# Causal attention of layer 1: scores computed by queries and again by keys, from bf16 stacks filled by DMA

**Profiler page.** One profiled execution on the slowest core, in us unless ns is written; L12 is line 12 of the kernel. 1 busy time (PEld: TensorE's weight loads), 2 busy tenths in 40 slices (PEclk: granted clock), 3 DMA queues, 4 the chain that ended last, 5 costly groups with the idle time before them and its releaser, 6 DMA issues.

```text
span 343.2 us, 5274 instructions; the slowest of 8 cores (340.5 to 343.2 us)
## 1 busy us (share of the span) xinstructions
PE 307.3 (90%) x1957; PEld 195.0 (57%) x1957; DVE 185.1 (54%) x394; ACT 169.2 (49%) x347; POOL 65.0 (19%) x85
## 2 busy tenths in 40 slices
PE   6898799999988799899998899988897897899887
PEld 2477688455453345564665668734454457546685
DVE  0744573575674767767685197249332118624452
ACT  1555543556434757666675455536742552233412
POOL 1552298006699000000000000000000017000000
PEclk9999999999999989999999999999999999899999
DMA  7995000000000000000000370000000000000000
GB/s 160 310 323 208 1 3 1 0 2 0 0 0 1 2 0 3 0 2 2 2 1 3 97 292 2 2 0 1 2 0 0 0 2 0 3 0 2 0 2 8
DMA packets 2329, 12.31 MB, mean 36 GB/s; under 512 B 512, under 2 KB 640, under 8 KB 1920
## 3 DMA queue, kind: packets, MB, share of 16 engines
q1 hardware_dynamic: 2304, 11.98, 11.0%
HBM read 11.91 MB, written 0.07 MB: 35 GB/s over the span
## 4 chain that ended last, share of the span: by engine, by line
PE 51%; issue 23%; DVE 12%; ACT 5%; POOL 4%; DMA 3%; SPq 1%; POOLq 0%; DVEq 0%; ACTq 0%
PE psum L778 5%; PE psum L1348 5%; PE psum L1329 3%; PE psum L1228 3%; PE psum L714 3%; PE psum L983 3%; PE psum L1409 3%; POOL big L1105 3%; DMA w_sb<-in_weights 3%; PE psum L727 2%; PE psum L221 2%; PE psum L1332 2%; PE psum L233 2%; PE psum L2067 2%; POOL big L1118 2%
## 5 line engine op out<-in xcount | busy, mean ns | idle before, releaser
L221 PE MATMUL psum<-ident 128*128 128x512 bf16 x192 | 51.0, 382 | 0.0
L1470 DVE TENSOR_REDUCE negmax<-psum 128x1 f32<-128x384 f32 (+3 forms) x48 | 28.6, 597 | 12.5 <-PE psum L1332 12.3
L983 PE MATMUL psum<-x_pad,w_sb 128*128 128x512 f32 x64 | 29.3, 598 | 0.5 <-DVE big L1055 0.5
L1437 ACT ACTIVATE expd<-psum,negmax 128x384 f32<-128x384 f32 (+3 forms) x41 | 21.1, 540 | 14.7 <-DVE negmax L1470 14.5
L221 PEld LDWEIGHTS psum<-ident 128*128 128x128 bf16 x192 | 18.6, 99 | 15.8 <-issue 1.1
L1775 POOL MEMSET big<- 128x4 f32 x1 | 0.1, 104 | 114.2 <-DVE x_pad L282 114.2
L778 PE MATMUL psum<-vals,probT 128*128 128x27 f32 (+7 forms) x148 | 20.5, 276 | 0.0
L824 DVE TENSOR_REDUCE smax<-psum 128x4 f32<-128x308 f32 x28 | 13.2, 472 | 12.4 <-PE psum L714 12.4
L778 PEld LDWEIGHTS psum<-vals,probT 128*128 128x128 f32 (+1 forms) x148 | 18.4, 191 | 2.1 <-issue 2.0
L714 PE MATMUL psum<-kheads,qT 128*128 128x308 f32 (+1 forms) x72 | 19.1, 383 | 0.3
L1105 POOL TENSOR_TENSOR big<-big 128x512 f32<-128x512 f32 x10 | 14.4, 1456 | 24.8 <-DVE big L1082 24.8
(11 more groups left out here) (383 smaller groups left out, 648.8 us busy)
## 6 DMA issues: line engine op xcount, KB each, us to landing
w_sb<-in_weights SPq DMA_DIRECT2D x1, 3264.0 KB, 11.6
w_sb<-in_weights SPq DMA_DIRECT2D x1, 2048.0 KB, 18.2
w_sb<-in_weights SPq DMA_DIRECT2D x1, 1104.0 KB, 21.5
w_sb<-in_weights SPq DMA_DIRECT2D x1, 896.0 KB, 9.5
w_sb<-in_weights SPq DMA_DIRECT2D x1, 832.0 KB, 23.0
w_sb<-in_weights SPq DMA_DIRECT2D x1, 720.0 KB, 24.0
w_sb<-in_weights SPq DMA_DIRECT2D x1, 704.0 KB, 11.4
ints_sb<-in_ints SPq DMA_DIRECT2D x1, 512.0 KB, 11.8
```

What stands on the lines that cost most here:

```text
L221: nc.tensor.matmul(bank[b].rearrange("p (n c) -> p n c", n=4), ident16[:, :], ident16[:, :].unsqueeze(1).broadcast_to([P, 4, P]), start=Tr ...
L983: nc.tensor.matmul(bank[n], w("l0f_w1", 512 * e + P * blk, 512 * e + P * blk + P), x_all, start=True, stop=True)\
L1437: ins = nc.scalar.activation(l1a_exp[u % 3][:, keys * n:keys * n + keys], bank[u % 3][:, keys * n:keys * n + keys], ACT.Exp, bias=negmax[u ...
L1470: nc.vector.tensor_reduce(negmax[u % 3][:, 0:nh], bank[u % 3][:, 0:nh * keys].rearrange("p (h k) -> p h k", h=nh), X, ALU.max, negate=True ...
```

**Timings so far.**

| what | value |
|---|---|
| median time (3 runs) | 346.91 us (346.46 to 347.0) |
| profiled execution, span of its slowest core (core 6) | 343.2 us |
| spans of the 8 cores | 340.5 to 343.2 us |
| busy in the span: TensorE, VectorE, ScalarE, GpSimd | 307.3, 185.1, 169.2, 65.0 us |
| attention block of layer 1 on that core: first projection to first matmul of the next block | 107.6 to 194.0 us |
| first and last maximum (VectorE) | 120.1, 183.7 us |
| landing of the 256 KB load of x after its issue | 2.8 us |

**Task.**

```python
q_r = _apply_rope(x @ wqr + bqr, cos, sin)
k_r = _apply_rope(x @ wkr + bkr, cos, sin)
v = (_gelu(x @ wkv + bkv) @ wv + bv).reshape(b, s, H, HD).transpose(0, 2, 1, 3)
q = _gelu(q_r).reshape(b, s, H, HD).transpose(0, 2, 1, 3)
k = _gelu(k_r).reshape(b, s, H, HD).transpose(0, 2, 1, 3)
scores = jnp.einsum('bhqd,bhkd->bhqk', q, k) / math.sqrt(HD)
scores = jnp.where(causal, -jnp.inf, scores)
attn = jax.nn.softmax(scores, axis=-1)
out = jnp.einsum('bhqk,bhkd->bhqd', attn, v)
```

**Modification.** The scores are computed twice. First with queries on partitions, for the row maximum alone (44 units, two banks). Then with keys on partitions, from the same stacks, in 40 units of 512 columns (three banks); their exponential is the moving operand of the product with the values as it is. The negated maximum is split into three bf16 parts, transposed by one small matmul for each group of four heads, copied, and sent by DMA into three more contraction rows of the query stacks, whose counterparts in the key stacks are ones. The stacks of all 16 heads are filled by 32 SBUF-to-SBUF transfers in place of matmuls and copies; for that the rows of the projections are permuted (weights by GpSimd, cos, sin and biases as they are loaded). The scale moves into the exponential.

```diff
-        def l1a_stack_pe(pe, n):
-            ...
-            for s in range(3):
-                mm = nc.tensor.matmul(bank[stack_bank(n)], select[:, which, s, 2 * pair:2 * pair + 2, :].rearrange("p h r -> p (h r)"),
-                                      parts[which][:, s, :], start=s == 0, stop=s == 2)
+        def stack_copy_sp(sp, side, part, half):
+            for n, product in enumerate(PRODUCTS):
+                if product[side] == part:
+                    sp.dma_start(stacks[side][8 * n:8 * n + 8, 8 * half:8 * half + 8, :],
+                                 parts[side][64 * half:64 * half + 64, part, :]).then_inc(sig("l1a_stack%d" % half), 16)
+
+        def l1a_sp(sp):
+            ...
+            for part in range(3):
+                for side in (K_SIDE, Q_SIDE):
+                    sp.wait_ge(sig(("l1a_k_parts", "l1a_q_parts")[side]), part + 1)
+                    stack_copy_sp(sp, side, part, 0)
+            for part in range(3):
+                for side in (K_SIDE, Q_SIDE):
+                    stack_copy_sp(sp, side, part, 1)
+            for g in range(L1A_GROUPS):
+                sp.wait_ge(sig("l1a_neg_turned"), g + 1)
+                if g >= 1:
+                    sp.wait_ge(sig("l1a_neg"), 16 * g)
+                dst = stacks[Q_SIDE][ROWS:ROWS + NEG_ROWS, HEADS4 * g:HEADS4 * g + HEADS4, :].rearrange("s h (i t) -> s (h i) t", i=NT)
+                sp.dma_start(dst, neg_turned[g % 2][:, :]).then_inc(sig("l1a_neg"), 16)
+        MAX_UNITS = [(g, i, heads) for g in range(L1A_GROUPS) for i, n in ((3, 1), (2, 1), (1, 2), (0, 4))
+                     for heads in (range(HEADS4 * g + a, HEADS4 * g + a + n) for a in range(0, HEADS4, n))]
+        EXP_UNITS = [(g, tiles, heads) for g in range(L1A_GROUPS) for tiles, n in (((0,), 1), ((1, 3), 1), ((2,), 2))
+                     for heads in (range(HEADS4 * g + a, HEADS4 * g + a + n) for a in range(0, HEADS4, n))]
+        NEG_LAG = 2
+        EXP_LAG = GROUP_UNITS + 6
+        WEIGH_STEP = 3
+        MAX_BANKS, EXP_BANKS, RESULT, BY_TOKEN, NEG_BANK = (0, 1), (2, 3, 4), 5, 6, 7
+        def l1a_max_pe(pe, u):
+            ...
+            if u % (2 * GROUP_UNITS) == 0:
+                pe.wait_ge(sig("l1a_stack%d" % (g // 2)), 2 * 16 * len(PRODUCTS))
+            if u >= len(MAX_BANKS):
+                pe.wait_ge(sig("self_negmax"), u - len(MAX_BANKS) + 1)
+            for n, h in enumerate(heads):
+                nc.tensor.matmul(scores[:, n, :], stacks[Q_SIDE][STACK, h, P * i:P * i + P], stacks[K_SIDE][STACK, h, 0:keys],
+                                 start=n == 0, stop=False, skip_group_check=True)
+            hide(scores[:, :, P * i:keys], ident16[:, :], hidden16[:, :], len(heads)).then_inc(sig("self_scores"), 1)
+        def l1a_exp_pe(pe, v):
+            g, tiles, heads = EXP_UNITS[v]
+            if v % EXP_GROUP == 0:
+                pe.wait_ge(sig("l1a_neg"), 16 * (g + 1))
+            if v >= len(EXP_BANKS):
+                pe.wait_ge(sig("self_exp"), v - len(EXP_BANKS) + 1)
+            ...
+                    nc.tensor.matmul(b[:, at:at + n], stacks[K_SIDE][STACK, h, P * k:P * k + P], stacks[Q_SIDE][STACK, h, P * k:T],
+                                     start=at == 0, stop=False, skip_group_check=True)
+            ...
         def l1a_pe(pe):
             l1a_prep_pe(pe)
-            keep_clock_up(pe, WARM_STEPS, 4)
-            pe.wait_ge(sig("consts"), 2)
-            for n in range(4):
-                l1a_stack_pe(pe, n)
-            for step in range(len(L1A_UNITS) + 8):
-                ...
-                    for n in range(len(heads) * (i + 1)):
-                        mm = nc.tensor.transpose(bank[3 + u % 2][:, P * n:P * n + P], l1a_exp[u % 3][:, P * n:P * n + P], ident)
+            keep_clock_up(pe, 3 * WARM_STEPS, 6)
+            for step in range(EXP_LAG + L1A_STEPS + WEIGH_STEP):
+                if step < L1A_STEPS:
+                    l1a_max_pe(pe, step)
+                if step >= GROUP_UNITS and step % GROUP_UNITS == NEG_LAG - 1 and step // GROUP_UNITS <= L1A_GROUPS:
+                    l1a_neg_pe(pe, step // GROUP_UNITS - 1)
+                if exp_unit(step) is not None:
+                    l1a_exp_pe(pe, exp_unit(step))
+                elif step < EXP_LAG:
+                    keep_clock_up(pe, WARM_STEP, BY_TOKEN)
+                l1a_weigh_step_pe(pe, step)
+                for args in l1a_batches(step, 2):
+                    l1a_by_token_pe(pe, *args)
             ...
         def l1a_prep_act(act):
-            def gelu(n):
-                act.wait_ge(sig("l1a_turned"), 3 * n + 3)
-                nc.scalar.activation(qT[:, 1 - n, :], qT[:, 1 - n, :], ACT.Gelu).then_inc(sig("l1a_gelu"), 1)
+            def gelu(side, name):
+                act.wait_ge(sig("l1a_turned"), 3 * side + 3)
+                nc.scalar.activation(parts[side][:, 0, :], qT[:, 1 - side, :], ACT.Gelu).then_inc(sig(name), 1)
+                act.wait_ge(sig(name), 1)
+                nc.scalar.activation(qT[:, 1 - side, :], qT[:, 1 - side, :], ACT.Gelu).then_inc(sig("l1a_whole"), 1)
+        def l1a_neg_parts_dve(dve, g):
+            ...
+            chain(dve, "dve", nc.vector.tensor_copy(p[:, 0:16], whole))
+            chain(dve, "dve", nc.vector.tensor_tensor(neg_rest[:, :], whole, p[:, 0:16], ALU.subtract))
+            chain(dve, "dve", nc.vector.tensor_copy(p[:, 16:32], neg_rest[:, :]))
+            nc.vector.tensor_tensor(p[:, 32:48], neg_rest[:, :], p[:, 16:32], ALU.subtract).then_inc(sig("l1a_neg_parts"), 1)
         # in the loads, for cos and sin:
+                    for half in range(2):
+                        rows = slice(64 * half, 64 * half + 64)
+                        sp.dma_start(w_sb[rows, turn:back], head_by_head(weights[rows, turn:back])).then_inc(sig("loaded_w%d" % i), 16)
+                        sp.dma_start(l1a_bias[rows, :], head_by_head(weights[rows, at:at + 4])).then_inc(sig("loaded_w%d" % i), 16)
```

More of the change, by code:

```diff
@@ L1147, in build_program @@
         HEADS4 = P // SLOT
[L1148 to L1178, removed]
@@ L1194, in bf16_room @@
[L1194 to L1210, removed]
@@ L1232, in l1a_stack_keep @@
[L1232 to L1240, removed]
+        NEG_ROWS = 3
+        STACK = slice(0, ROWS + NEG_ROWS)
@@ new lines, in build_program @@
+        stacks = [big[:, 4096 * n:4096 * n + 4096].bitcast(BF16).rearrange("p (h t) -> p h t", h=16) for n in range(2)]
+        parts = [w_sb[:, LAST_START + 768 * n:LAST_START + 768 * n + 768].bitcast(BF16).rearrange("p (s t) -> p s t", s=3) for n in range(2)]
+        l1a_rest = [w_sb[:, LAST_START + 1536 + T * n:LAST_START + 1536 + T * n + T] for n in range(2)]
+        assert LAST_START + 1536 + 2 * T <= COL["l0f_g"][0]
+        const_rows = sb("const_rows", [NEG_ROWS, 2, T], BF16)
+        negs = [sb(f"negs{i}", [P, 16]) for i in range(2)]
@@ new lines, in build_program, with exp_unit @@
+        neg_rest = sb("neg_rest", [P, 16])
+        NEG_COLS = 80
+        neg_parts = [sb(f"neg_parts{i}", [P, NEG_COLS], BF16) for i in range(2)]
+        neg_turned = [sb(f"neg_turned{i}", [NEG_ROWS * 16, P], BF16) for i in range(2)]
+        K_SIDE, Q_SIDE = 0, 1
+        SCALE = 8 ** -0.5
+        def exp_unit(step):
+            g, n = (step - EXP_LAG) // GROUP_UNITS, (step - EXP_LAG) % GROUP_UNITS
+            return EXP_GROUP * g + n if 0 <= g < L1A_GROUPS and n < EXP_GROUP else None
+        L1A_W_ORDER = (2, 3, 0, 1)
@@ new lines, in build_program, with l1a_const_pool @@
+        l1a_w = sb("l1a_w", [P, 4 * P])
+        def l1a_const_pool(pool):
+            loaded(pool, "l1a_ks")
+            at = COL["l1a_q"][0]
+            nc.gpsimd.tensor_copy(l1a_w[:, :].rearrange("p (m r h) -> p m r h", r=8, h=8),
+                                  w_sb[:, at:at + 4 * P].rearrange("p (m h r) -> p m r h", r=8, h=8)).then_inc(sig("self_ones"), 1)
+            nc.gpsimd.memset(const_rows[:, 0, :], 1.0).then_inc(sig("self_ones"), 1)
+            nc.gpsimd.memset(const_rows[:, 1, :], 0.0).then_inc(sig("self_ones"), 1)
+            for i in range(2):
+                nc.gpsimd.memset(neg_parts[i][:, :], 0.0).then_inc(sig("self_ones"), 1)
@@ L1272, in l1a_values_dve @@
                                     ALU.add).then_inc(sig("self_v_kept"), 1)
[L1274 to L1284, removed]
@@ L1302, in l1a_prep_act, with hide @@
             act.wait_ge(sig("self_projected"), 5)
             nc.scalar.activation(qT[0:32, 2, :], bank[4][0:32, :], ACT.Gelu, bias=vec("l1a_bkv", 32)).then_inc(sig("l1a_gelu"), 1)
[L1304 to L1307, removed]
+            second_part(K_SIDE, "l1a_k_parts")
+            gelu(Q_SIDE, "l1a_q_parts")
+            second_part(Q_SIDE, "l1a_q_parts")
             norm_table()
+        def hide(out, lhsT, rhs, blocks):
+            return nc.tensor.matmul(out, lhsT, rhs.unsqueeze(1).broadcast_to([P, blocks, P]), start=False, stop=True, skip_group_check=True)
@@ new lines, in result_parts, with l1a_weighted_pe @@
+        def result_parts(g, first):
```

(82 more changed lines are left out.)

308 lines of the change are left out of this document (129 added, 179 removed).

**Predicted.** TensorE was taken to bound the stage; the loop would take 52 us against 64.4, first scores would move from 119.5 to about 124 us, and the tail lose perhaps 1 us: net gain about 8 us, 339 us, range 332 to 346.5 us.

**Outcome.** The kernel now needs 1.9% more time.

| | before | after |
|---|---|---|
| median time | 346.69 us (345.87 to 347.0, 4 runs) | 352.43 us (350.78 to 355.41, 4 runs) |
| ratio, 95% interval | | 1.0188 (1.0135 to 1.0242) |
| profiled execution: its slowest core's span | 343.2 us (core 6) | 351.7 us (core 1), of 353.5 us device time |
| spans of the 8 cores | 340.5 to 343.2 us | 344.3 to 351.7 us |
| mean granted clock of the cores | 0.985 to 1.000 | 0.942 to 0.965 |

All three engines work less, and the kernel takes longer. Rows of after are those of core 1, its slowest, where no other core is named; stretches of different kernels are compared on core 0 of each.

What follows compares the result with a forecast made beforehand.

Steps and rivals of the forecast that it cites:

- what the two passes save: In the loop: scores computed twice, without transposes and in-loop stack builds, take 52 us against 64.4.
- TensorE's work: In the loop: about 28 us removed, about 12 us added, so TensorE needs some 43 us instead of 59.
- three phases: In the loop: 17 steps of maxima alone, 27 with both kinds of scores, 15 exponentials; together 52 us.
- maxima alone: First loop phase: 17 steps at 0.7 us, VectorE's 0.6 and a handover, 12 us.
- mixed steps: Middle loop phase: 27 steps with both kinds of scores at 1.05 us each, 28 us.
- exponentials alone: Last loop phase: 15 exponentials at 0.65 us with a wait for the last maximum's transfer, 12 us.
- the price ahead of the loop: Before the first scores: sixteen transfers issued by one queue, the last landing, move them from 119.5 to about 124 us.
- one landing of 2.8 us: Ahead of the loop: the last stack transfer must land, sized by a 256 KB load that took 2.8 us.
- The slower case that I named: Mixed steps keep 1.33 us, transfers land at 127 us: last exponential at 191 us, kernel 352 us; slower had chance 0.11.
- the tail: Behind the last exponential: without its transposes and copies it loses perhaps another 1 us, less unseen waits.

Runs made afterwards that it cites:

- the short fill: Changed kernel with four of its 32 stack transfers, all 67 contraction rows kept, 64 rows of each stack preset to a constant: 337.37 us, ratio 0.9763.

**Why the prediction was wrong.**

The change computes the attention scores twice, by queries for the maximum and by keys for the exponential, to spare 160 transposes, their copies and the stacks built by matmul; it fills the stacks by DMA instead. I forecast 339 us; it took 352.43 us, 1.0188 times the 346.69 us of before. On core 0 the first scores came 6.3 us later after the block's first projection than forecast (22.7 against 16.4 us), and the loop, from them to the end of the last exponential, took 58.5 us against 52: together 12.8 of the 13.4 us that were missed.

**The main cause** is the fill of the stacks by DMA. With only four of its 32 transfers, and everything else kept (all 67 contraction rows and both passes; the scores then hold one of the eight products and a constant), the kernel took 337.37 us, 0.9763 of before. The other 28 transfers are thus worth about 14.7 us, more than the 5.7 us by which the change lost. It acts in two ways, on core 0: the first scores come 22.7 us after the block's first projection instead of 15.4 with the short fill and 11.9 before; and the loop behind them, to the last scores by keys, takes 57.2 instead of 51.6 us, because the fill's second half holds up the first transfer of the maximum and because TensorE, idle for that transfer, then works on at the lower of its two clocks, 1.2 GHz. With all 32 transfers kept and the query side's 16 issued by GpSimd's queue, the second effect went and the first stayed: the first scores came after 22.4 us, that loop took 50.6 us, and the kernel 343.75 us.

**Right: what the two passes save.** I had put the loop at 52 us, against 64.4 before, by counting VectorE's and TensorE's work in three phases. Before, it took 65.2 us on the core that I had read and 63.8 us on the other seven. With the four transfers it took 51.1 to 52.9 us on the eight cores, and with the fill on two queues 51.6 to 52.4 us. Within the 52 us the phases miss both ways: maxima alone 13.1 us (put at 12), mixed steps 24.6 us (put at 28; 0.94 us each instead of 1.05), exponentials alone 14.2 us (put at 12), on core 1 with four transfers. That the sum fits so closely is in part luck. TensorE's work, which I had going from 59 to 43 us, went from 60.2 us in the loop before to 46.4 us in the one with two queues, both on core 0: a saving of 13.8 us instead of 16. The row that I read for the transposes (16.8 us) is one of two groups of them; the other has 8.3 us more. In the whole changed kernel VectorE's and ScalarE's busy times fell by 17.5 and 19.0 us; TensorE's fell by 4.9 us alone, with more idle matmuls and matmuls at half clock in it.

**Wrong: the price ahead of the loop.** The step was that sixteen transfers must be issued by one queue and the last must land, with the first scores 16.4 us after the first projection (124 against 107.6 us). I sized it by the issues, about 0.7 us each, and one landing of 2.8 us. Those figures by themselves add up to 125.5 us (111.8 and 10.9 and 2.8), so 124 was already 1.5 us short. The issues were as forecast: 16 in 11.66 us on core 1. But the data came 6.3 us after the last of them. The fill moved 65 to 69 GB/s at a mean share of 0.57, about 9 of 16 DMA engines, where the weight loads of the same kernel reach 318 GB/s; at 69 GB/s the 1 MB of a half takes 15 us. The step that failed is thus the term for the data: one landing of 2.8 us stood where 1 MB had to move at the rate of the transfers' form, eight destination partitions in runs of 1 KB. The changed kernel's records of such packets have a mean of 0.12 us, and eight engines at 1 KB in 0.12 us make 68 GB/s. The Trainium skill, in "DMA: Bandwidth & Descriptors", section "Why a DMA increments its semaphore by 16 and not by 1", says that a DMA uses the largest number of engines, at most 16, that divides the slowest dimension of both of its sides; for 8 partitions that is 8. The trace nearly agrees with that rule: the share of 0.57 is slightly above one half. With the query side's transfers issued by GpSimd's queue the share rose to 0.95 and the rate to 106 GB/s, and yet the first scores came only 0.3 us sooner.

**Wrong: what is off the path stays off it.** The second half of the fill was in my sum nowhere, since the loop needs it only at its 23rd step. It went on until about 147 us on core 1, and there the first transfer of the maximum, 12 KB, took 4.2 us from issue (144.35) to use (148.57); with the fill out of the way, by the four transfers or by two queues, it took 2.5 or 2.6 us on all eight cores. Giving it a queue of its own, ScalarE's, changed nothing clear of the noise (5.3 us from issue to use on core 0, where it had been 5.5, and 350.61 us in all): its packets moved only when the last 1 KB packets of the fill had. Making the fill faster did: with two queues filling, the keys' scores started 13.3 instead of 16.1 us after the queries', and the kernel took 343.75 us, ratio 0.9939 (0.9924 to 0.9954). That is the smallest edit tried that makes the change a gain.

**Wrong: the clock was left out.** In the changed kernel the granted clock of core 1 was 0.60 and 0.55 (8 us stretches from 124 and 132 us) and 0.59 and 0.50 (from 148 and 156 us). The first fall came at 125.6 us, within the 11.8 us that TensorE stood still for the stacks; the second at 149.4 us, 0.9 us after its wait of 1.5 us for the maximum had ended. The first cost little: with more idle matmuls in the wait it was mostly gone, and the stretch of the maxima took 15.7 instead of 16.1 us on core 0. The second is in the loop's time: where it lasted 6.8 us (core 4) the loop to the last scores by keys took 55.4 us, where it lasted 17.1 us (core 1) 59.4 us, and with two queues filling, where neither it nor the wait occurred, 50.2 to 51.1 us on the eight cores. With more idle matmuls ahead, two executions of the same program had cores of 333.7 to 337.2 us at a mean clock of 0.990 to 1.000 and one of 345.0 us at 0.965. The half clock and the waits overlap in time, so I give them no separate prices; what is measured is the 14.7 us for all of it. The Trainium skill, in "TensorE: Matmul & The Clock Gate", Part 1, has the rule that the gate follows how busy TensorE has been; the changed kernel agrees with it where the clock fell in the wait of 11.8 us. A loop whose score matmuls had 11 contraction rows in place of 67 does not: TensorE was busy 8.00 of 8 us there at a granted clock of 0.50.

**The other way out.** The slower case that I named, mixed steps at the old 1.33 us and a start at 127 us, gave 352 us, which is near the measured time, for other reasons. The mixed steps took 1.09 us on core 0 and 1.21 us on core 1 in the mean, and 0.94 us where the clock was full. The start at 127 us was 19.4 us after the first projection of the core that I had read; 22.7 us was measured.

**Right: the tail.** I expected 1 us less behind the last exponential. From its end to the next block's first matmul it was 9.2 us on every core before and is 8.2 us on every core of the changed kernel.

What stays open: how the half clock is set off at the second wait, which is only 1.5 to 2.8 us long in the changed kernel. In the profiles of the four kernels that fill by one queue with all 32 transfers all 32 cores had that wait (1.3 to 4.0 us) and the half clock with it, for 6.8 to 20.5 us; the 16 cores of the two kernels without the wait had no fall there. Whether the wait alone does it, or also the lighter work of the maxima before it, was not tried.

**What to carry to other kernels.**

Work moved from a busy engine to DMA is priced by the rate at which transfers of that form move, and not by the issues alone: take how many engines are busy with them and how long one packet takes from a trace that has such transfers, and compare the bytes with the slack that is there. A transfer that is issued behind a long fill waits for it, however small it is, and here also from ScalarE's queue. And where TensorE is made to stand still in an otherwise dense stretch, the stretch behind it has to be priced at the lower clock as well.

**What the runs showed of the hardware that was not expected.**

- Score matmuls with 11 contraction rows kept the clock down: with TensorE busy 8.00 of 8 us the granted clock stayed at 0.50, and the kernel took 376.92 us; with 67 rows, most of them a constant, it was back at 0.93 with 7.30 of 8 us busy, and the kernel took 337.37 us. Everything else was nearly the same (the first scores 14.2 and 15.4 us after the projection). Whether it is the number of rows or the data in them was not tried.
- A transfer of 12 KB on ScalarE's otherwise unused queue moved its first packet 3.5 us after its issue, and 0.02 us behind the last 1 KB packet of SyncE's fill, which was under way at a share of 0.58; without a fill it was 1.4 us. On all eight cores the first packet came within 0.15 us of the fill's last.
- GpSimd's queue moved its half of the fill beside SyncE's (58.3 and 37.0% of the engines' time in the same 8 us, where SyncE's queue alone had 58.3%), and its trace records packets of 4 KB where SyncE's has 1 KB. A 4 KB packet took 0.45 us, a 1 KB packet beside it 0.12 us.
- SBUF to SBUF, in runs of 1 KB, the engines moved about 7.6 GB/s each while busy (69 GB/s at 0.57 of 16), the weight loads in the first 20 us of the same core 18 GB/s (253 GB/s at 0.86).
